# A linear attention over head-mixed rows: software pipeline over pairs of batch rows, transposed input, shifted copies

### What does this kernel compute?

```python
def _L3_attn_ref(x, Wqkv, Wout, bout, gamma, beta):      # x: (8, 373, 64), after a layer norm
    HEADS, DH = 8, 8
    qkv = (x @ Wqkv).reshape(b, n, 3, HEADS, DH).transpose(2, 0, 3, 1, 4)
    q, k, v = (qkv[0], qkv[1], qkv[2])
    k = jax.nn.softmax(k, axis=-2)                       # over the tokens
    q = q * SCALE
    A = jnp.einsum('bhid,bhie->bhde', k, q)              # 8 x 8 per head
    out = jnp.einsum('bhjd,bhde->bhje', v, A)            # (b, head, token, e)
    out = out.reshape(b, n, c)                           # no transpose: 8 (head, token) rows make one
    out = out @ Wout + bout
    ...                                                  # layer norm, gamma, beta
h = h + _L3_attn_ref(_layernorm(h, axis=-1), ...)
h = h + _L3_ffn_ref(_layernorm(h, axis=-1), ...)
```

### Which lines change?

The norm ahead of the block also transposes its result and writes the rows of a pair to the two halves of the partitions, where the attention reads them. GpSimd's staging and the transposes inside the block are gone. Most tiles have two buffers. The queues of TensorE, ScalarE and VectorE hold the steps of different pairs in one iteration, with the output of pair c-4 at its end. The attention's result goes to device memory with one DMA, and eight DMAs per pair read it back, 64 pieces of 373 elements each, into four copies that are each shifted by two columns against the last. The output contracts over 64 rows, 2 matmuls for each token tile, 6 per pair, which are 12 passes. The bias is added by VectorE. GpSimd clears the line-up tile.

```diff
+
+                def turned_to(b):
+                    if turn == "paired":
+                        return flipped[D * (b % 2):D * (b % 2) + D, b // 2, PADL:PADL + TP]
+                    return flipped[0:D, b, PADL:PADL + TP]
 
...
                     if turn is not None:
                         for b in turned_by_dve:
                             dve.wait_ge(turned, b + 1)
-                            ins = dve.tensor_copy(flipped[0:D, b, PADL:PADL + TP], turn_ps[0:D, b % 4, 0:TP])
+                            ins = dve.tensor_copy(turned_to(b), turn_ps[0:D, b % 4, 0:TP])
...
-                            ins = act.activation(flipped[0:D, b, PADL:PADL + TP], turn_ps[0:D, b % 4, 0:TP], ACT.Copy)
+                            ins = act.activation(turned_to(b), turn_ps[0:D, b % 4, 0:TP], ACT.Copy)
...
-        normalise("a3_ln", state, normed, 1e-5)
+        normalise("a3_ln", state, normed, 1e-5, turn="paired")
+        o_rows = nc.dram_tensor("a3_o_rows", (B // 2, 2, 8, 8, T), F32, kind="Internal").ap()
...
+            pairs_of, copies, lead = B // 2, 4, 6
+            x_t = flipped[:, :, PADL:PADL + TP]
+            k_exp = sb("a3_k_exp", [P, 2, TP], F32, ctx)
+            v_t = sb("a3_v", [P, 2, T], F32, ctx)
+            q_tok = sb("a3_q_tok", [P, 2, NT, P], F32, ctx)
+            k_tok = sb("a3_k_tok", [P, 2, NT, P], F32, ctx)
+            mass = sb("a3_mass", [P, pairs_of, 4], F32, ctx)
+            pair = sb("a3_pair", [P, 2, P], F32, ctx)
+            o_t = sb("a3_o", [P, 2, T], F32, ctx)
+            in_line = sb("a3_in_line", [D, 2, NT * 8 * P + 8], F32, ctx)
+            k_ps = ctx.enter_context(nc.psum_tensor("a3_k_ps", [P, 2, 512], F32))
+            v_ps, q_ps, kt_ps, pair_ps, o_ps, y_ps = (ctx.enter_context(nc.psum_tensor(f"a3_{n}_ps", [P, 512], F32)) for n in ("v", "q", "kt", "pair", "o", "y"))
...
             @block.sync
             def _(sp):
-                sp.wait_ge(lined_up, 1)
-                for c in range(0, B // 2):
-                    sp.wait_ge(o_ready.sem, o_ready.at(c))
-                    sp.sem_inc(bearer, 1)
-                    sp.wait_ge(y_sum.sem, y_sum.at(c - 1))
-                    sp.sem_inc(bearer, 1)
+                sp.wait_ge(cleared, 2)
+                for c in range(pairs_of):
+                    sp.wait_ge(o_ready, c + 1)
+                    sp.dma_start(o_rows[c].rearrange("s h e t -> (s h e) t"), o_t[:, c % 2, :]).then_inc(o_stored, 16)
+                    sp.wait_ge(o_stored, 16 * (c + 1))
+                    if c > 1:
+                        sp.wait_ge(y_sum, c - 1)
                     for s in range(2):
-                        for h in range(8):
-                            sp.dma_start(in_line[8 * s:8 * s + 8, h * T:(h + 1) * T], o_t[D * s + 8 * h:D * s + 8 * h + 8, :]).then_inc(lined_up, 16)
+                        for q in range(copies):
+                            r = 16 * q + 8 * s
+                            at = lead - 2 * q
+                            sp.dma_start(in_line[r:r + 8, c % 2, at:at + 8 * T].rearrange("e (h t) -> e h t", h=8), o_rows[c, s].rearrange("h e t -> e h t")).then_inc(lined_up[c % 2], 16)
+                for k in range(2):
+                    sp.wait_ge(lined_up[k], 16 * copies * pairs_of)
 
             @block.gpsimd
             def _(pool):
-                pool.sem_inc(staged.sem, staged.buffers)
-                for c in range(0, B // 2):
-                    pool.wait_ge(x_sum.sem, x_sum.at(c - 1))
-                    for s in range(2):
-                        ins = pool.tensor_copy(tile[:, :, s, :], pairs(normed)[:, c, s, :, :])
-                    ins.then_inc(staged.sem, 1)
+                for k in range(2):
+                    pool.memset(in_line[:, k, :], 0.0).then_inc(cleared, 1)
 
             @block.tensor
             def _(pe):
-                for x in (x_sum, k_sum, v_sum, q_sum, kt_sum, pair_sum, o_sum, y_sum):
-                    pe.sem_inc(x.sem, x.buffers)
-
-                def output(c):
-                    pe.wait_ge(y_read.sem, y_read.at(c - 1))
-                    pe.wait_ge(lined_up, c * lines + (lines + 1))
+                def keys(c):
+                    if c > 1:
+                        pe.wait_ge(exped, c - 1)
+                    pe.matmul(k_ps[:, c % 2, 0:T], W("a3_qkv", P, 2 * P), x_t[:, c, 0:T], start=True, stop=True).then_inc(k_sum, 1)
+
+                def values(c):
+                    if c > 0:
+                        pe.wait_ge(v_ready, c)
+                    pe.matmul(v_ps[:, 0:T], W("a3_qkv", 2 * P, 3 * P), x_t[:, c, 0:T], start=True, stop=True).then_inc(v_sum, 1)
+
+                def queries(c):
+                    if c > 0:
+                        pe.wait_ge(q_ready, c)
                     for j in range(NT):
-                        y = y_ps[0:TK[j], j * P:(j + 1) * P]
-                        for g in range(8):
-                            at = 8 * P * j + g
-                            mm = pe.matmul(y, in_line[:, at:at + 8 * (TK[j] - 1) + 1:8], W("a3_out", g * P, (g + 1) * P), start=(g == 0), stop=(g == 7))
-                    mm.then_inc(y_sum.sem, 1)
-
...
+                def turn_keys(c):
+                    pe.wait_ge(padded, 1)
+                    pe.wait_ge(exped, c + 1)
+                    if c > 0:
+                        pe.wait_ge(kt_ready, c)
                     for j in range(NT):
+                        mm = pe.transpose(kt_ps[:, j * P:(j + 1) * P], k_exp[:, c % 2, j * P:(j + 1) * P], ident)
+                    mm.then_inc(kt_sum, 1)
+
+                def key_query(c):
+                    pe.wait_ge(kt_ready, c + 1)
+                    pe.wait_ge(q_ready, c + 1)
+                    if c > 0:
+                        pe.wait_ge(pair_ready, c)
                     for j in range(NT):
+                        mm = pe.matmul(pair_ps[:, 0:P], k_tok[0:TK[j], c % 2, j, :], q_tok[0:TK[j], c % 2, j, :], start=(j == 0), stop=(j == NT - 1))
+                    mm.then_inc(pair_sum, 1)
+
+                def outputs(c):
+                    pe.wait_ge(pair_ready, c + 1)
+                    pe.wait_ge(v_ready, c + 1)
+                    if c > 0:
+                        pe.wait_ge(o_ready, c)
+                    pe.matmul(o_ps[:, 0:T], pair[:, c % 2, :], v_t[:, c % 2, :], start=True, stop=True).then_inc(o_sum, 1)
+
+                def mix_heads(c):
+                    pe.wait_ge(lined_up[c % 2], 16 * 2 * copies * (c // 2 + 1))
+                    if c > 0:
+                        pe.wait_ge(y_read, c)
                     for j in range(NT):
+                        for g in range(2):
+                            at = 8 * P * j + g + lead
+                            mm = pe.matmul(y_ps[:, j * P:(j + 1) * P], in_line[:, c % 2, at:at + 8 * (P - 1) + 1:8], W("a3_out", g * P, (g + 1) * P), start=(g == 0), stop=(g == 1))
+                    mm.then_inc(y_sum, 1)
+
+                for c in range(pairs_of + 4):
+                    if c < pairs_of:
+                        keys(c)
+                        values(c)
+                    if 1 <= c <= pairs_of:
+                        turn_keys(c - 1)
+                    if c < pairs_of:
+                        queries(c)
+                    if 1 <= c <= pairs_of:
+                        key_query(c - 1)
+                    if 2 <= c <= pairs_of + 1:
+                        outputs(c - 2)
+                    if 4 <= c:
+                        mix_heads(c - 4)
...
+                def exponentials(c):
+                    act.wait_ge(top, c + 1)
+                    if c > 1:
+                        act.wait_ge(kt_sum, c - 1)
+                    act.activation(k_exp[:, c % 2, 0:T], k_ps[:, c % 2, 0:T], ACT.Exp, bias=mass[:, c, 0:1], accum_out=mass[:, c, 1:2]).then_inc(exped, 1)
+
+                def keep_queries(c):
+                    act.wait_ge(q_sum, c + 1)
+                    if c > 1:
+                        act.wait_ge(pair_sum, c - 1)
+                    act.activation(q_tok[:, c % 2, :, :], q_ps[:, 0:NT * P].rearrange("p (j d) -> p j d", d=P), ACT.Copy).then_inc(q_ready, 1)
+
+                def keep_keys(c):
+                    act.wait_ge(kt_sum, c + 1)
+                    if c > 1:
+                        act.wait_ge(pair_sum, c - 1)
+                    act.activation(k_tok[:, c % 2, :, :], kt_ps[:, 0:NT * P].rearrange("p (j d) -> p j d", d=P), ACT.Copy).then_inc(kt_ready, 1)
+
+                act.activation(table_primer[:, :], ident[:, 0:1], ACT.Exp)
+                for c in range(pairs_of + 1):
+                    if c < pairs_of:
+                        exponentials(c)
+                    if c > 0:
+                        keep_keys(c - 1)
+                    if c < pairs_of:
+                        keep_queries(c)
 
...
-                chain = Chain(nc, ctx, dve, "a3_chain")
-                chain.link(dve.memset(k_exp[:, T:TP], 0.0))
-                for x in (x_ready, top, v_ready, pair_ready, o_ready, y_read):
```

(134 more changed lines are left out.)

### Where does the old version spend its time?

How to read it: one execution, slowest core, us unless ns; L and a number is a source line. 1 busy time by engine, 2 the same in 40 slices (tenths; PEclk the granted TensorE clock), 3 DMA queues, 4 the chain that set the end, 5 groups by cost and what they waited for, 6 DMA issues and landing times. The chain is left out here.

```text
span 2281.8 us, 31098 instructions
## 1 busy us (share of the span) xinstructions
PE 1775.4 (78%) x11174; PEld 1212.6 (53%) x11174; DVE 1348.7 (59%) x2215; ACT 1143.2 (50%) x2430; POOL 708.0 (31%) x555
## 2 busy tenths in 40 slices
PE   3869999884999993765899999942399997856378
PEld 1446666542566562544577777741145545645356
DVE  5279888735988977855355544455666665241332
ACT  3678777657977872222334343311366664320033
POOL 0047666602766761000000000100165663230014
PEclk9969999986999996787799999955599997878679
DMA  3013222200322222000000000000000000000000
GB/s 121 7 41 94 75 79 77 68 5 16 87 76 81 88 75 86 1 1 0 1 2 2 2 2 2 2 0 0 0 1 1 1 1 1 1 1 10 4 1 14
DMA packets 24411, 64.16 MB, mean 28 GB/s; under 512 B 5957, under 2 KB 7237, under 8 KB 23621
## 3 DMA queue, kind: packets, MB, share of 16 engines
q1 hardware_dynamic: 24261, 62.19, 8.8%
HBM read 59.88 MB, written 1.53 MB: 27 GB/s over the span
## 5 line engine op out<-in xcount | busy, mean ns | idle before, releaser
L805 DVE TENSOR_TENSOR_SCAN hidden<-keep,add_ps 128x746 f32<-128x746 f32 x256 | 426.6, 1697 | 67.4 <-PE add_ps L697 33.9
L770 ACT ACTIVATE keep<-steps,decay 128x744 f32<-128x744 f32 x256 | 232.6, 909 | 83.9 <-DVE hidden L805 83.9
L842 POOL TENSOR_TENSOR flipped<-hidden,c_all 128x746 f32<-128x746 f32 x128 | 208.9, 1639 | 100.7 <-DVE hidden L805 96.2
L1516 DVE TENSOR_REDUCE f_tops<-f_s_ps 128x1 f32<-128x256 f32 (+2 forms) x384 | 134.9, 412 | 139.5 <-PE f_s_ps L1350 139.4
L1487 ACT ACTIVATE f_probs<-f_r_ps 128x746 f32<-128x746 f32 (+2 forms) x192 | 109.5, 580 | 192.1 <-PE f_r_ps L1409 192.1
L759 ACT ACTIVATE scaled<-drive,b_turned 128x256 f32<-128x256 f32 (+1 forms) x384 | 189.5, 493 | 25.9 <-PE add_ps L697 25.3
L721 PE MATMUL y_ps<-flipped,early_weights 128*128 128x512 f32 (+3 forms) x512 | 188.0, 491 | 12.4 <-POOL flipped L842 12.3
L697 PEld LDWEIGHTS add_ps<-early_weights,scaled 128*128 128x128 f32 (+1 forms) x1152 | 148.6, 149 | 90.6 <-issue 61.4
L697 PE MATMUL add_ps<-early_weights,scaled 128*128 128x128 f32 (+1 forms) x1152 | 176.1, 282 | 25.3 <-DVE add_ps L795 15.1
L1854 POOL TENSOR_SCALAR a_probs<-a_probs,a_inverse 128x373 f32<-128x373 f32 (+1 forms) x128 | 161.3, 1272 | 111.1 <-DVE a_inverse L2013 111.1
L761 ACT ACTIVATE scaled<-drive,b_turned 128x128 f32<-128x128 f32 (+1 forms) x384 | 148.3, 386 | 0.0
(11 more groups left out here) (389 smaller groups left out, 3657.1 us busy)
## 6 DMA issues: line engine op xcount, KB each, us to landing
c_all<-bc_rows SPq DMA_DIRECT2D x128, 373.0 KB, 3.4
late_weights<-w SPq DMA_DIRECT2D x1, 4026.5 KB, 13.8
early_weights<-w SPq DMA_DIRECT2D x1, 2165.5 KB, 17.9
rows<-r SPq DMA_DIRECT2D x1, 1624.0 KB, 12.0
x_sb<-x SPq DMA_DIRECT2D x1, 1544.0 KB, 6.3
sel_f<-sel SPq DMA_DIRECT2D x1, 1024.0 KB, 13.4
a_in_line<-a_o SPq DMA_DIRECT2D x64, 11.7 KB
bc_rows<-low SPq DMA_DIRECT2D x16, 46.6 KB, 1.5
```

Of the source, the lines that this page charges most:

```text
L770: act.activation(both(keep[h])[:, :, 1:T], of_pair(steps, h, c)[:, :, 1:T], ACT.Exp, scale=decay[:, 1, h * NS + n:h * NS + n + 1]).then_in ...
L805: dve.tensor_tensor_scan(hidden[h], keep[h], add_ps[:, h, first:first + wide], 0.0, ALU.mult, ALU.add).then_inc(hidden_ready, 1)
L842: pool.tensor_tensor(seen[u % 8], hidden[h], c_all[g % 2], ALU.mult).then_inc(seen_ready, 1)
L1516: dve.tensor_reduce(tops[g][0:m, qt, col:col + 1], s_ps[0:m, slot(k), 0:w], AX.X, ALU.max, negate=True).then_inc(s_drained, 1)
```

### How fast was the old version?

| what | value |
|---|---|
| time, median of 3 runs (lowest to highest) | 2278.8 us (2263.89 to 2279.68) |
| profiled execution, its own time | 2283.63 us |
| its span | 2281.8 us |
| PE busy | 1775.4 us (78%) |
| DVE busy | 1348.7 us (59%) |
| ACT busy | 1143.2 us (50%) |
| POOL busy | 708.0 us (31%) |

### What was expected?

The prediction took the last attention block to bound itself, with line-up DMAs and output alternating. Its end was to move from 2148.5 to about 2088 us, 60 us earlier, less 2 us for slower pieces: 2221 us, range 2205 to 2241.

### What happened to the run time?

New time over old: 0.9855, so faster.

The changed kernel takes 2242.56 us (median of 4 runs, 2239.57 to 2244.88) against 2278.7 us before: the medians differ by 36.1 us. The ratio over the fast runs is 0.9855, 95% interval 0.9819 to 0.9891. The prediction said 2221 us, with 2241 us as the upper end of its range. The profiled execution took 2241.2 us, with a span of 2239.4 us.

The account below looks back on a forecast made before the run.

Parts of the forecast that it names:

- the turn inside the norm: Norm ahead of the block: eight turns of 0.85 us and their copies, about 6.5 us added.
- the length of the line-up reads: Line-up of a pair: 3 us of issue and 4 us behind it, 9 us from store to last landing.
- the pace of the pairs: Last attention: pair 3's line-up queues behind those of pairs 1 and 2, lands near 2082 us, output ends near 2086.
- a load of 373 KB that lands in 3.4 us: Basis for the line-up reads: this load's time, set against 764 KB read per pair.
- The forecast's way to a slower kernel: Line-up reads: 373-element pieces to eight partitions run almost serially, some 30 us a pair, kernel near 2300 us; slower 0.01.
- 2 us for slower pieces: Whole block: 2 us taken off the 60 us earlier end, for slower small pieces.
- The forecast gain of 34 us from the fewer passes: Output of each pair: 48 passes become 12, 11.3 us becomes about 2.8, removing 34 us over four pairs.
- The first pair's store: Start of the block: first pair's result comes two iterations later, near 2057 us instead of 2053.5.

### Why was the prediction right and wrong?

The direction was right and the size too large: 58 us were forecast and 36.1 us came. The 2242.56 us lie 1.6 us above the range's upper end of 2241 us, less than the spread of the four runs (2239.57 to 2244.88 us), but the 22 us between forecast and measured gain are clear of it.

**The main cause of the gain is that a pair no longer pays 12 us of DMAs and 11.4 us of matmuls one behind the other.** "The block" below is the last attention, 111.5 us before and 70.0 us after. Its outputs followed each other every 23.5 us before and every 11.6 to 13.9 us after, because two things changed at once: the line-up (the DMAs that bring the heads into one line) now runs beside the output of another pair, and the output has 12 passes instead of 48. Either of the two alone brings most of the gain. In the table the block is cut at the first pair's hand-over to the DMAs, at its first output and at its last one; all times are us.

| kernel | to the first hand-over | first line-up | first to last output | last output to end | block |
|---|---|---|---|---|---|
| before: alternating, 48 passes | 16.5 | 12.2 | 70.4 | 12.4 | 111.5 |
| new pipeline, old direct DMAs, one copy, 48 passes | 11.2 | 12.1 | 38.6 | 12.8 | 74.7 |
| new pipeline, one copy through device memory, 48 passes | 11.2 | 6.8 | 38.6 | 12.8 | 69.3 |
| four copies, 12 passes, reads wait for the output ahead | 11.2 | 14.4 | 47.7 | 4.2 | 77.5 |
| the change | 11.2 | 15.9 | 38.7 | 4.2 | 70.0 |
| the change, with reads into 16 partitions | 11.2 | 11.2 | 25.9 | 4.2 | 52.4 |

With the old DMAs and the old 48 passes, but in the new pipeline, the block is 36.8 us shorter than before. With the shifted copies and 12 passes, but with line-up and output alternating as in the old order, it is 34.0 us shorter. Together they give 41.5 us and not 70.8. In each of the three, 5.3 us are the earlier first hand-over (11.2 us into the block instead of 16.5), of which the turn inside the norm takes back 4.4 us ahead of the block.

**The step that failed is the length of the line-up reads, and with it the pace of the pairs.** The prediction took 9 us from the store's issue to the last landing and 7 us of it for the reads, and had the fourth pair's line-up land 16 us after the first one's, 5.3 us a pair. (Three reads of 7 us, one behind the other, would have taken 21 us even by its own term.) It scaled a load of 373 KB that lands in 3.4 us, one that fills 128 partitions. Measured were 15.9 us (2047.85 to 2063.78), 13.5 of them for the reads, and 38.7 us from the first landing to the last, 12.9 us a pair. These two terms came out 6.9 and 22.7 us too long.

The reason is that a read into 8 partitions ran on 8 of the 16 DMA engines: the share was 0.52 to 0.54, at 71 GB/s, with 8 or 9 packets in flight at the median. With the same bytes in the same pieces but 16 partitions per read, the share was 0.94 to 0.95, with 16 or 17 packets in flight; a pair's reads took 7.6 us, the block 52.4 us and the kernel 2226.58 us. That lies inside the forecast range, but with 11.2 us from store to landing and 8.6 us a pair instead of 9 and 5.3; the better start made up for a part. Pieces eight times as long, still into 8 partitions, left the block at 69.75 us, and half of the copies halved the reads to about 7 us, so it was neither the piece length nor a latency. The forecast's way to a slower kernel, pieces to eight partitions that run almost one after another at 30 us a pair, named the right place; it overstated the cost, and the sum kept only 2 us for slower pieces. The Trainium skill, "DMA: Bandwidth & Descriptors", section "Why a DMA increments its semaphore by 16 and not by 1", says that a DMA takes the largest number of engines up to 16 that divides the slowest dimension of both sides: 8 for 8 partitions, 16 for 16. The shares of both runs agree.

**The forecast gain of 34 us from the fewer passes does not add to that of the overlap.** An output did fall from 11.3 to 3.3 us, a little above the 2.8 forecast, and in the alternating order the block fell by 34.0 us. But once the line-up runs beside the output, only the last output is in the open. With one copy and 48 passes in the same pipeline the block was 69.3 us, as short as 70.0 us with four copies and 12 passes. The copies multiply the bytes read by four, and on 8 engines this cost what the passes saved. On 16 engines the trade pays: 52.4 us, 17 us less than with one copy and 48 passes, where TensorE and not the reads sets the pace.

**The overlap in the changed kernel itself is worth little**, because an output of 3.3 us is all it can hide: when the reads wait for the output before them, as in the old order, the block is 77.5 us, 7.5 us longer.

**The start was better than forecast.** The turn inside the norm was put at 6.5 us and the norm grew by 4.4 us: the 24 transposes took 4.6 us, 0.58 us a batch row instead of 0.85. The first pair's store was expected 20 us after the point where the block used to start. It came 4.4 us of turn and 11.2 us of attention (2036.66 to 2047.85) after that point, 15.6 us. This gave back some 4 us of what the reads took.

**A store queued behind reads on the same queue.** The first store landed in 2.4 us. The second, issued at 2053.04 us while the reads ran, let the next reads go at 2063.94 us, after a wait of 10.7 us. The same page of the Trainium skill, section "Queues, rings and completion order", says that on each DMA engine descriptors are consumed in ring order, which agrees with this wait. The gap it leaves is small: the next reads are issued 0.2 us after the last ones have landed. What a store on another queue would bring was not tried.

### What carries over to other kernels?

Find the loop in which two costs alternate first. There are two ways out, to run them side by side or to cut one of them, and their gains do not add: once the shorter cost is hidden, cutting it buys only its last turn (here 8.6 us, which the longer first line-up of the four copies took back), and once it is cut, hiding it buys little (here 7.5 us). When matmuls are traded for DMA bytes, look at the DMA share while those DMAs run. Here a share near one half, with reads waiting in the queue, meant that half of the engines had no work, and the number of partitions of a read, not the size of its pieces, was the thing to change. Scale a DMA's duration only from one with the same shape.

### What did the runs show that was not expected?

One DMA engine moved bytes at nearly the same slow rate in short and in long pieces: the reads ran at 71 GB/s in pieces of 1,492 bytes and at 77 GB/s in pieces of 11,936 bytes, about 9 GB/s for each of 8 engines. With 16 engines into 16 partitions the rate was 126 to 127 GB/s, 8 GB/s for each. The weights' load of 3642.5 KB (of 1,024 bytes) into 128 partitions landed in 12.3 us, 303 GB/s or 19 for each of 16. Why the engines were slower in the reads than in that load was not separated here.

The same unchanged layers ended up to 18 us apart in different executions (the block began between 2024.08 and 2042.33 us in the seven profiled ones after the change), as much as half the measured gain. Differences of a few us in one layer are read from that layer's stretch.
